# Layer 0 scan: skip products and y at other steps; layer 3 mixer: GpSimd makes 24 score products, TensorE adds up tiles in the order they become ready

**Profiler page.** How to read it: one execution, slowest core, us unless ns; L and a number is a source line. 1 busy time by engine, 2 the same in 40 slices (tenths; PEclk the granted TensorE clock), 3 DMA queues, 4 the chain that set the end, 5 groups by cost and what they waited for, 6 DMA issues and landing times. The chain is left out here.

```text
span 1159.4 us, 18534 instructions
## 1 busy us (share of the span) xinstructions
PE 921.2 (79%) x5579; PEld 562.6 (49%) x5579; DVE 846.7 (73%) x1648; ACT 633.1 (55%) x1370; POOL 519.9 (45%) x527
## 2 busy tenths in 40 slices
PE   5978799999667866568888888769999285778992
PEld 3423354444445552222223322258999154766981
DVE  7887999999999367878887887176544658986333
ACT  3487799897243443327766667834543293135432
POOL 2066798899501423301111111225653566326763
PEclk9978899999877988759999999959999587868996
DMA  9000000000000301410011110061110200001113
GB/s 318 1 1 1 1 1 1 1 1 1 1 1 0 146 1 34 131 29 23 22 27 18 30 29 3 2 256 38 45 37 27 76 0 1 1 28 47 52 47 123
DMA packets 28014, 46.29 MB, mean 40 GB/s; under 512 B 8720, under 2 KB 16408, under 8 KB 26896
## 3 DMA queue, kind: packets, MB, share of 16 engines
q1 hardware_dynamic: 22672, 34.66, 9.6%
q0 software_dynamic: 4096, 8.35, 2.5%
q10 hardware_dynamic: 1152, 2.10, 0.5%
HBM read 34.45 MB, written 12.58 MB: 41 GB/s over the span
## 5 line engine op out<-in xcount | busy, mean ns | idle before, releaser
L2106 DVE TENSOR_REDUCE sb_l_mxp<-ps 128x2 f32<-128x1024 f32 (+3 forms) x152 | 171.3, 1163 | 41.0 <-PE ps L1919 39.8
L1048 POOL TENSOR_TENSOR sb_gs<-sb_hs,sb_xp 128x512 f32<-128x512 f32 x128 | 162.4, 1304 | 23.9 <-PE ps L680 19.4
L2049 ACT ACTIVATE sb_l_pT<-ps 128x512 f32<-128x512 f32 (+3 forms) x256 | 111.4, 520 | 76.9 <-PE ps L1974 75.7
L680 PE MATMUL ps<-sb_gs,sb_ident 128*128 128x512 f32 x256 | 132.2, 608 | 0.2
L3058 PE MATMUL ps<-sb_hT,sb_f_shared 128*128 x936 | 118.5, 276 | 1.9 <-ACT sb_hT L3091 1.9
L3058 PEld LDWEIGHTS ps<-sb_hT,sb_f_shared 128*128 128x128 f32 x936 | 110.8, 192 | 3.1 <-issue 2.7
L1974 PE MATMUL ps<-sb_l_qk 51*128 51x512 bf16 (+3 forms) x384 | 88.4, 333 | 18.6 <-ACT sb_l_pT L2049 8.3
L3158 POOL DMA_INDIRECT moe_y<-sb_f_rows,sb_f_rowi x64 | 64.2, 1002 | 52.4 <-DVE sb_f_rows L3130 40.1
L3099 ACT ACTIVATE sb_f_hid<-ps 128x512 f32<-128x512 f32 x78 | 46.6, 597 | 73.9 <-PE ps L3058 73.9
L3069 PE MATMUL ps<-sb_sw_f_out,sb_f_hid 128*128 x624 | 82.7, 276 | 0.7 <-DVE sb_f_hid L3119 0.6
L951 ACT ACTIVATE sb_dA<-sb_dt,sb_negA 128x512 f32<-128x512 f32 x109 | 77.8, 713 | 9.7 <-DVE sb_hs L854 9.0
(11 more groups left out here) (418 smaller groups left out, 2139.6 us busy)
## 6 DMA issues: line engine op xcount, KB each, us to landing
sb_sw_f_in<-w_f_in SPq DMA_DIRECT2D x2, 2048.0 KB, 9.9
sb_sw_f_out<-w_f_out SPq DMA_DIRECT2D x2, 2048.0 KB, 12.7
sb_l_qk<-spill SPq DMA_DIRECT2D x112, 32.0 KB
spill<-sb_l_parts SPq DMA_DIRECT2D x12, 256.0 KB, 3.0
moe_y<-c_f_zero SPq DMA_DIRECT2D x1, 2048.0 KB, 9.2
sb_sw_f_up<-w_f_up SPq DMA_DIRECT2D x1, 2048.0 KB, 12.0
moe_h<-sb_f_rows SPq DMA_DIRECT2D x8, 256.0 KB, 4.4
sb_f_rows<-moe_y SPq DMA_DIRECT2D x8, 256.0 KB, 6.1
```

Of the source, the lines that this page charges most:

```text
L680: pe.matmul(ps[:, 4 + e * CPB + hf, :], ident[:], gs[:, p % SL, :], start=False, stop=n == DS - 1).then_inc(acc, 1)
L1048: gp.tensor_tensor(gs[:, q % SL, :], hs[:, q % SL, :], cs[:, k % 2, hf * CH:(hf + 1) * CH], ALU.mult).then_inc(times_c, 1)
L2049: ac.activation(pT[e % 3][:, h, 0:width], ps[:, bank[n_bank], 0:width], ACT.Exp, scale=L2_SCALE).then_inc(exped, 1)
L2106: dv.tensor_reduce(dst, src, AX_X, ALU.max).then_inc(max_out, 1)
```

**Timings so far.**

| what | before |
|---|---|
| median of 3 runs (lowest to highest) | 1165.45 us (1164.25 to 1167.2) |
| the profiled execution: its time, its span | 1160.65 us, 1159.4 us |
| busy: PE, DVE, ACT, POOL | 921.2, 846.7, 633.1, 519.9 us |
| layer 0 scan, 120 to 200 us: PE, DVE, ACT, POOL busy | 70.93, 77.27, 71.12, 71.90 of 80 us |
| layer 3, 945 to 955 us: PE, DVE, ACT, POOL busy | 9.84, 8.50, 9.99, 8.86 of 10 us |
| layer 3, 985 to 1005 us: PE, DVE, ACT, POOL busy | 16.34, 18.91, 3.98, 8.23 of 20 us |
| layer 3: the first score product on VectorE starts, the last sum of scores ends | 934.54, 978.57 us |
| layer 3: the output's first ACT instruction after the last divide starts | 1014.61 us |

**Computes.**

```python
# layer 0 mixer: selective scan, 256 channels, 16 states (bound clips to 0..1)
def step(h, inp):
    u_t, dt_t, B_t, C_t = inp
    dA = exp(-dt_t[..., None] * A)
    h = dA * h + (dt_t * u_t)[..., None] * B_t[:, None, :]
    return h, einsum('bdn,bn->bd', h, C_t)
y = bound(y + x * D); y = bound(y * silu(z)); out = y @ W_out.T

# layer 3 mixer: each token attends over its own 8 heads, twice, with rotated q and k
scores = einsum('bsnd,bsmd->bsnm', q, k) / HEAD_DIM ** 0.25
aw = softmax(scores, axis=-1)
attn = einsum('bsnm,bsme->bsne', aw, v)
a = attn1 - lam * attn2
rms = rsqrt(mean(a * a, axis=-1, keepdims=True) + EPS)
a = (a * rms * ln_w + ln_b) * (1.0 - LAMBDA_INIT)
out = a.reshape(b, s, E) @ Wo
```

**Patch.** In layer 0 the skip products of batch 0 are put between the copies of the C rows and at the first two steps, and three of those of batch 1 ahead of the output product of batch 0; VectorE adds the outputs of batch 0 at other steps. GpSimd's preparation of the rows of layer 1 (splitting them into three bf16 parts) goes ahead of a wait for TensorE's projection and leaves out the 128 columns of b_o; the gated constants stay behind that wait. In layer 3 GpSimd makes 24 products without summing them, VectorE makes 8 and does all 32 sums, with four buffers for the products. GpSimd weighs 8 tiles, VectorE 8; VectorE reduces two tiles (from a layout with the summed index innermost) and TensorE adds 14, in the order (1, 3, 0, 2, 4, 6, 5) of each batch. The softmax of batch 0 is shifted after tile 8, that of batch 1 directly after the scores. The mean's factor and epsilon move into the square root on ScalarE.

```diff
-                pe.wait_ge(dt_out, ET * NCH + 2)
+                if e > 0:
+                    pe.wait_ge(dt_out, ET * NCH + 1)
...
             for key in first_rows:
                 bank3 = bank3_row(key)
+                if key[0] == "c":
+                    skip_product(0, 0, key[2])
...
+                if q < CPB:
+                    skip_product(0, 1, q)
                 p = q - LAG
                 if p >= 0:
                     b, n, e, hf = steps[p]
-                    if n == 0:
-                        skip_product(b, e, hf)
+                    if p == per_b + per_n - 1:
+                        skip_product(1, e, hf)
                     pe.wait_ge(times_c, p + 1)
                     pe.matmul(ps[:, 4 + e * CPB + hf, :], ident[:], gs[:, p % SL, :], start=False,
                               stop=n == DS - 1).then_inc(acc, 1)
+                    if p == per_b - 1:
+                        for part in Y_ORDER[:-1]:
+                            skip_product(1, *part)
                     if p % per_b == per_b - 1:
                         bank3 = outputs(b, 0, bank3)
...
-            add_at = {per_b + LAG + 1 + 2 * hf: hf for hf in range(CPB)}
+            add_at = {per_b + LAG + 2 + hf: hf for hf in range(CPB)}
...
+            gpsimd_layer1_rows()
             gp.wait_ge(xz_mm, 4 * NCH)
-            gpsimd_layer1_constants()
+            gpsimd_layer1_gated()
...
+    def gpsimd_layer1_gated():
+        rows, wo = w["w_l1_rows"], w["w_l1_o"]
+        gp.wait_ge(l1_const, 1)
+        for b in range(B):
+            gp.tensor_tensor(l1_bog[:, b], rows[:, 3 * D:4 * D], gate[:, 1, 0, b, :], ALU.mult).then_inc(l1_const, 1)
+            gp.tensor_tensor(l1_wog[:, b], wo[:], gate[:, 1, 0, b, :], ALU.mult).then_inc(l1_const, 1)
...
-        score_pool = lambda t, c: c == 1 and t % 4 != 3
-        weigh_pool = lambda t: t in (1, 4, 6, 9, 12, 14)
-        sum_vector = lambda t: t % TPC == TPC - 1
+        score_pool = lambda t, c: c == 1 or t % 2 == 1
+        weigh_pool = lambda t: t % TPB in (1, 3, 4, 6)
+        SUMS = [b * TPB + t for b in range(B) for t in (1, 3, 0, 2, 4, 6, 5)]
+        sum_vector = lambda t: t % TPB == TPB - 1
+        scores_of = lambda t, pool: [(t, c) for c in range(2) if score_pool(t, c) == pool]
...
+        def score_buffer(t, c):
+            n = at["score", t, c] - 1
+            half_, z = (n % 2, n // 2 % 2)
+            return pr[:, 2 * half_ + 1 if score_pool(t, c) else 2 * half_, z * CH:(z + 1) * CH]
+
+        def products(t, c):
+            keys = qk[:, t % ROT] if score_pool(t, c) else rotated(t)
+            q_ = qk[:, t % ROT, c:NQ:2, :].unsqueeze(2).to_broadcast([P, H3, H3, D3])
+            k_ = keys[:, NQ + c:2 * NQ:2, :].unsqueeze(1).to_broadcast([P, H3, H3, D3])
+            pz = score_buffer(t, c).rearrange("p (n m d) -> p n m d", n=H3, m=H3)
+            return pz, q_, k_
+
+        def buffer_read(e, t, c):
+            four_back = [key for key in at if key[0] == "score" and score_pool(*key[1:]) == score_pool(t, c)
+                         and at[key] == at["score", t, c] - 4]
+            for _, t_, c_ in four_back:
+                e.wait_ge(sum_v, at["summed", (t_, c_)])
...
-        def products(t, c):
-            keys = qk[:, t % ROT] if score_pool(t, c) else rotated(t)
-            q_ = qk[:, t % ROT, c:NQ:2, :].unsqueeze(2).to_broadcast([P, H3, H3, D3])
-            k_ = keys[:, NQ + c:2 * NQ:2, :].unsqueeze(1).to_broadcast([P, H3, H3, D3])
-            pz = pr[:, int(score_pool(t, c)), 0:H3 * H3 * D3].rearrange("p (n m d) -> p n m d", n=H3, m=H3)
-            return pz, q_, k_
+            else:
+                e.wait_ge(sum_v, SCORES)
 
         def weighted(t):
-            w_ = sc[:, t, 0].rearrange("p n m -> p m n").unsqueeze(3).to_broadcast([P, H3, H3, E3])
-            v_ = (v[:, t] if weigh_pool(t) else v_ps(t)).unsqueeze(2).to_broadcast([P, H3, H3, E3])
+            w_, v_ = sc[:, t, 0], v[:, t] if weigh_pool(t) else v_ps(t)
+            if sum_vector(t):
+                w_ = w_.unsqueeze(2).to_broadcast([P, H3, E3, H3])
+                v_ = v_.rearrange("p m e -> p e m").unsqueeze(1).to_broadcast([P, H3, E3, H3])
+                return weigh_buffer(t).rearrange("p (n e m) -> p n e m", n=H3, e=E3), w_, v_
+            w_ = w_.rearrange("p n m -> p m n").unsqueeze(3).to_broadcast([P, H3, H3, E3])
+            v_ = v_.unsqueeze(2).to_broadcast([P, H3, H3, E3])
             return weigh_buffer(t).rearrange("p (m n e) -> p m n e", m=H3, n=H3), w_, v_
+
+        def values_made(e, t):
+            b = t // TPB
+            e.wait_ge(qkv_mm, QKV0 + (TPB + 3 if b == 0 else NT + 1))
+            e.wait_ge(v_out, V0 + CPB * (b + 1))
...
-            for t in range(NT):
-                if sum_vector(t):
-                    continue
+            for t in SUMS:
...
-                n = 2 * NQ if score_pool(t, 1) else NQ
...
-                if t == TPB + 5:
+                if t == TPB + 4:
...
+            def sum_scores(t, pool):
+                for _, c in scores_of(t, pool):
+                    dv.wait_ge(prod_g if pool else prod_v, at["score", t, c])
+                    dv.tensor_reduce(sc[:, t, c], products(t, c)[0], AX_X, ALU.add).then_inc(sum_v, 1)
+
+            for t in range(NT + 1):
+                for _, c in scores_of(t, False) if t < NT else ():
                     pz, q_, k_ = products(t, c)
-                    if n > 1:
-                        dv.wait_ge(sum_v, n - 1)
+                    dv.wait_ge(qk_copy, t + 1)
+                    buffer_read(dv, t, c)
                     dv.tensor_tensor(pz, q_, k_, ALU.mult).then_inc(prod_v, 1)
-                    summed(sc[:, t, c], pz, n)
+                    sum_scores(t, False)
+                if t > 0:
+                    sum_scores(t - 1, True)
+                if t == TPB - 2:
+                    difference()
                 if t == TPB:
-                    difference()
-                if t == TPB + 3:
                     softmax_shift(0)
-                if t == TPB + 5:
+                if t == TPB + 4:
...
-                ac.activation(ss, ss, ACT.Sqrt).then_inc(rms_out, 1)
+                ac.wait_ge(*squares_read[c])
+                ac.activation(ss, ss, ACT.Sqrt, scale=1.0 / E3, bias=lam[:, 3:4]).then_inc(rms_out, 1)
...
-                    dv.tensor_reduce(a(t), weigh_buffer(t).rearrange("p (m x) -> p x m", m=H3), AX_X,
+                    dv.tensor_reduce(a(t), weigh_buffer(t).rearrange("p (x m) -> p x m", m=H3), AX_X,
...
-            for t in (0, 2, 3, 5):
-                weigh(t)
+                i = dv.tensor_tensor(blocks(flat[:, 0:part * E3]), blocks(ps[:, ROT + c, 0:part * E3]), wide(0, part),
+                                     ALU.mult)
+                if own(c):
+                    i = dv.tensor_tensor(blocks(flat[:, part * E3:]), blocks(a_own[:, c // CPB]), wide(part, n), ALU.mult)
+                i.then_inc(mixed, 1)
+
             softmax_shift(1)
+            weigh(0)
+            weigh(2)
+            softmax(1)
+            weigh(5)
             weigh(7)
-            softmax(1)
             weigh(8)
+            weigh(10)
             mean_square(0)
-            weigh(10)
+            weigh(13)
             mean_square(1)
-            weigh(11)
+            weigh(15)
             divide(0)
-            weigh(13)
             divide(1)
...
-            def pool_sums(src, dst):
-                gp.tensor_tensor(src[:, :, 0:4], src[:, :, 0:4], src[:, :, 4:8], ALU.add).then_inc(*g_step.up())
-                gp.wait_ge(*g_step.now())
-                gp.tensor_tensor(src[:, :, 0:2], src[:, :, 0:2], src[:, :, 2:4], ALU.add).then_inc(*g_step.up())
-                gp.wait_ge(*g_step.now())
-                gp.tensor_tensor(dst, src[:, :, 0], src[:, :, 1], ALU.add).then_inc(sum_g, 1)
-
             gp.wait_ge(*ld["rest"])
             for b in range(B):
                 gp.tensor_tensor(wog[:, b], wo[:], gate[:, 3, 0, b, :], ALU.mult).then_inc(wo_gated, 1)
                 gp.wait_ge(wo_gated, WO + b + 1)
             for t in range(NT):
-                if not score_pool(t, 1):
-                    continue
-                n = at["score", t, 1]
-                pz, q_, k_ = products(t, 1)
-                gp.wait_ge(qk_copy, t + 1)
-                if n > 1:
-                    gp.wait_ge(sum_g, n - 1)
-                gp.tensor_tensor(pz, q_, k_, ALU.mult).then_inc(prod_g, 1)
...
+                for _, c in scores_of(t, True):
+                    pz, q_, k_ = products(t, c)
+                    gp.wait_ge(qk_copy, t + 1)
+                    buffer_read(gp, t, c)
+                    gp.tensor_tensor(pz, q_, k_, ALU.mult).then_inc(prod_g, 1)
```

More of the change, by code:

```diff
@@ L103, in _program @@
             w[name] = sb("s" + name, list(A[name].shape), A[name].dtype)
-    l1_rows3 = sb("l1_rows3", [96, 4 * D], BF16)
+    l1_rows3 = sb("l1_rows3", [96, 3 * D], BF16)
     l1_sel3 = sb("l1_sel3", [96, P], BF16)
@@ L1073, in _program, with gpsimd_layer1_rows @@
```

(102 more changed lines are left out.)

8 lines of the change are left out of this document (1 added, 7 removed).

**Forecast.** VectorE's queue was taken to set the pace where the change acts. Gains of 4.5 + 3 + 7 = 14.5 us, less 1.5 us for new waits, gave 1152.5 us, with 1144 to 1160 us to hold 8 times in 10.

**Effect.** New time over old: 0.9869, so faster.

The changed kernel takes 1149.45 us (median of 4 executions, 1147.57 to 1150.87), the kernel before 1165.48 us (1164.25 to 1167.2). The ratio is 0.9869, 95% interval 0.9845 to 0.9893: 15.3 us or 1.3% faster. The profiled execution took 1150.39 us. The ratios leave out one slow execution, 1162.66 us of the last variant in the experiments, which lay over 1.5% above the fastest of its kernel.

A forecast was written before the change was run, and what follows sets the result against it.

The forecast's parts named there:

- 4.5 us in the scan: Layer 0 scan: moved skip products and GpSimd row work cut VectorE's waits for TensorE, 4 to 5 us off.
- 3 in the scores: Layer 3 scores: the last sum comes 3 us earlier than 978.57 us.
- 7 in the mixer's tail: Layer 3 after the scores: less VectorE weighing and reducing, small operations and new waits set off, about 7 us off.
- 1.5 for new waits: Whole kernel: 1.5 us taken off the summed gain of 14.5 us for new waits.
- TensorE's extra work would be hidden: Layer 3 tail: GpSimd and TensorE get their last tiles early enough to hide work they take over; no separate size.
- the 4 to 5 us that I counted: Layer 0 scan: net gain from VectorE's waits of 3.38, 1.08 and 1.34 us, some idle coming back elsewhere.
- GpSimd's earlier row work for layer 1: Scan start: GpSimd's row work leaves it, counted within the scan's 4 to 5 us.
- not four as I wrote: Layer 3 scores: the softmax shift, for which ScalarE stood 3.39 us, comes four tiles earlier.
- fewer waits alone: Layer 3 scores: VectorE keeps 40 score instructions, so the gain, 3 us, comes only from fewer waits.
- the 7.6 us of removed work: Layer 3 tail, VectorE: weighings 2.4, dropped reductions 3.8 and faster remaining reductions 1.4 us, together 7.6 us.
- the reduction's own gain: Layer 3 tail: the two remaining VectorE reductions fall from 1.92 to about 1.2 us with a contiguous source, 1.4 us together.
- The way to a slower kernel that I named: Layer 3 contention: all 24 GpSimd products take 2.21 us, scores last 53 us, time about 1177 us; slower given 0.04.

The follow-up runs named there:

- the last variant in the experiments: Changed kernel with four tiles reduced by VectorE, lambda's small operations earlier and GpSimd's layer 1 row work left as before the change: 1148.2 us, ratio 0.9855.

**Why the prediction was right, and which terms were off.**

Main cause of the outcome: the kernel became 15.3 us faster (ratio 0.9869, interval 0.9845 to 0.9893; 0.9891 when measured again) because VectorE, the engine that set the pace in both stages before, waits less for TensorE in layer 0's scan and has a shorter and better ordered queue in layer 3's mixer. Made alone, the move of the skip products took 7.9 us off (ratio 0.9932), the layer 3 part 9.0 us (0.9923), and the move of GpSimd's row work nothing (1.0006). The layer 3 stage, from ScalarE's first copy of rotated q and k to its last square root, went from 80.3 to 71.1 us.

- **I forecast 1152.5 us, from 4.5 us in the scan, 3 in the scores, 7 in the mixer's tail, less 1.5 for new waits.** The time measured was 1149.45 and then 1151.16 us. The direction and the main mechanisms held. Of the terms, the scan was sized too low and the tail too high, and one step failed: that TensorE's extra work would be hidden.
- **The scan was worth more than the 4 to 5 us that I counted.** I had added up the largest waits at the start and at the batch boundary and taken part of them off again. All waits of VectorE for TensorE's B rows and outputs in the scan were 10.2 us before and 4.0 us with the skip products moved alone, 6.2 us less; in the changed kernel they were 5.8 and 3.1 us in its two traces. From VectorE's second scan to its last is 205.8 to 206.1 us in four traces with the old order of the skip products and 197.9 to 202.2 us in ten with the new one, 5.8 us less in the mean.
- **I counted GpSimd's earlier row work for layer 1 as part of that gain; made alone it gained nothing (ratio 1.0006).** GpSimd was ready earlier, but its product of dt and u waited for VectorE to clip dt and then ran beside VectorE's own: 2.32 us for that instruction instead of 1.53.
- **The scores: 3 us forecast.** From the first copy of q and k to the last sum of scores it was 44.4 us before (934.1 to 978.57) and 40.6 us after (933.6 to 974.15), 3.9 us less. ScalarE's wait of 3.39 us for the softmax shift is gone; the shift comes three tiles earlier in VectorE's queue, not four as I wrote. I had put the gain down to fewer waits alone, but 1.4 us of it is busy time of VectorE (35.35 to 33.95 us).
- **The tail: 7 us forecast, 5.4 measured (from the last sum of scores to the last square root, 35.9 to 30.5 us).** The 1.5 us that I took off for new waits bring my figure to 5.5 us, but that fit is partly luck: VectorE's busy time fell by 8.6 us (33.95 to 25.38), more than the 7.6 us of removed work that I had added up, and its waits for the other engines rose from 1.2 to 4.7 us. The step that failed was that TensorE's extra work would be hidden. TensorE now adds 14 tiles at 1.79 us each and is busy from 975.3 to 1002.0 us, 23.84 of 24 us in the window from 979 to 1003 us. The limit went from VectorE to TensorE. With four tiles reduced by VectorE instead of two, VectorE does 2.4 us more but waits 1.9 instead of 6.8 us, the stage is 1.9 us shorter, and the kernel took 1146.1 us. I had the reduction's own gain right: 1.22 us instead of 1.92 with the summed index innermost.
- **The early softmax and the order of the sums were needed.** With the softmax of batch 1 later the kernel took 1155.34 us, with TensorE's sums in rising order 1156.12 us, 5.9 and 6.7 us more than the changed kernel (4.2 and 5.0 us more than in its second measurement). In the layer 3 stage they cost 4.0 and 5.3 us, about half of the 9.2 us that the stage had gained.
- **The way to a slower kernel that I named, all 24 products of GpSimd stretched from 1.26 to 2.21 us, did not come about.** In the trace after, one of the 24 took 2.25 us, as one of 12 took 2.21 us before; the median stayed at 1.26 us. Contention came in a place that I had not priced: the subtraction in the early softmax of batch 1 takes 2.78 us on VectorE beside GpSimd's weighing (975.11 to 977.14 us), and 1.23 us in the kernel whose softmax comes later. These 1.6 us lie in the queue ahead of all of batch 1.
- **Traces and medians disagree by 5.7 us**, since the trace of before was of an execution 4.8 us under its median. A second trace of that kernel spent 4.9 us more in layers that the change doesn't touch (647.2 for 642.3 us). In the other direction, the trace after reached its second scan 2.9 us later than the trace of before.

**What to carry to other kernels.**

When work goes from the engine that is full to one that is half idle, count what the receiving engine must do between its first possible start and the last need, not its mean load: here 14 tiles of 1.79 us filled TensorE's tail, and giving two tiles back made the stage 1.9 us shorter. In a queue that runs in order, work that isn't needed yet (a skip product, three weighings ahead of a softmax) is paid by all who wait behind it; moving the skip products cost no instruction and alone gave 7.9 us here. An engine that comes free earlier gains nothing if its next operand comes no earlier.

**What the runs showed of the hardware.**

- TensorE's granted clock was lower where its work had gaps. From 979 to 1003 us it was 0.72 before, with gaps, and 1.00 after, without. A tile's sum took 1.95 us at full clock (2.4 GHz; 1.79 us between starts), and 3.43 us as the first one after 7.23 us of idling (1.2 GHz for most of it, granted clock 0.55). After a gap of 2.01 us the next tile took 3.35 us (granted clock 0.58). How long the lower clock lasts differs between executions: the changed kernel's 14 sums, without a break, took 26.7 us in one trace and 28.2 us in another.
- The clock in the opening differs by execution and not by kernel: in the window from 16 to 50 us it was 0.90 in the trace after, 0.95 in the first and 1.00 in the second trace of before, and 1.00 in the fastest execution of a variant. VectorE's second scan starts at 81 us in some and 84 us in others, also between kernels whose code is the same up to there (81.0 us before, 84.1 us with the layer 3 part alone). What decides it is open.
- VectorE and GpSimd got in each other's way by whole instructions where VectorE's had both operands in SBUF, or was a small operation on a scalar. The product of dt and u (both operands in SBUF) took 2.32 us from 78.57 us on, and GpSimd's product had held on until 79.82 us. The operation on 128 x 2 elements took 1.22 us, from 950.65 to 951.87 us, beside a product of GpSimd from 950.59 to 951.85 us, and 0.16 us where it started as GpSimd's product ended. VectorE's sums and its products with one operand in PSUM took 0.6 to 0.7 us beside the same products of GpSimd. The Trainium skill's page "SBUF — State Buffer", section "SBUF: two separate sides", has the pair of ports that the two share as "an exclusive lock, not a bandwidth split", held for a whole instruction; these traces agree.
- The reduction of 1024 elements to 128 took 1.90 to 1.94 us with the summed index at a step of 128 elements and 1.22 us with it innermost. The Trainium skill's page "SBUF — State Buffer" says that each access that crosses to a new 16-byte line pays a penalty (section "Door 1: The DMA port swizzle"); the trace agrees in direction, and no run here varies the step.
